# Six homes instead of four for the lots of W2 in a squeeze-expand-gate kernel

## The edit

From the second chunk of phase 2 on, lots go round six homes instead of four. The two new homes are the two buffers of `turned` and two of the three of `packed`, now allocated as one tile each. Lot number i, counted from the second chunk, goes to home i mod 6 and waits until the lot that last used the home has been transposed; the first use of each new home waits for the end of phase 1. GpSimd waits, ahead of half 1, until the last lot of W2 has been transposed. Phase 1 and the first chunk of phase 2 keep four homes. Because six does not divide eight, the loop over chunks of phase 2 on TensorE and the loop over chunks of phase 1 on VectorE are written out instead of being hardware loops.

```diff
+    MORE = 2
-        turned = [sb(f"turned{s}", [P, GC, P]) for s in range(2)]
-        packed = [sb(f"packed{s}", [P, GC, P]) for s in range(PACKED)]
-        raw = [sb(f"raw{s}", [P, LOT * GC, P]) for s in range(RAW)]
+        turned2 = sb("turned", [P, 2 * GC, P])
+        packed2 = sb("packed", [P, 2 * GC, P])
+        turned = [turned2[:, s * GC:(s + 1) * GC, :] for s in range(2)]
+        packed = [packed2[:, s * GC:(s + 1) * GC, :] for s in range(2)] + [sb("packed_third", [P, GC, P])]
+        raw = [sb(f"raw{s}", [P, LOT * GC, P]) for s in range(RAW)] + [turned2, packed2]
...
+        def lot_home(half, phase, j, q):
+            return (LOTS * (j - 1) + q) % (RAW + MORE) if phase == 1 and j > 0 else q % RAW
+        homes = [lot_home(*lot) for lot in all_lots]
+        lot_uses = {lot: homes[:n + 1].count(homes[n]) for n, lot in enumerate(all_lots)}
+        lot_before = {lot: next((all_lots[m] for m in range(n - 1, -1, -1) if homes[m] == homes[n]), None)
+                      for n, lot in enumerate(all_lots)}
...
             def load_lot(half, phase, j, q):
-                if type(j) is int and lots(half, phase, j, q) > RAW or type(j) is not int:
-                    sp.wait_ge(prep_made, items(half, phase, j, LOT * (q - RAW) + LOT - 1))
+                home, before = lot_home(half, phase, j, q), lot_before[half, phase, j, q]
+                if before is not None:
+                    sp.wait_ge(prep_made, items(*before[:3], LOT * before[3] + LOT - 1))
+                if home >= RAW and (j - 1) * LOTS + q < RAW + MORE:
+                    if raw[home] is turned2:
+                        sp.wait_ge(group_made, products(half, 0, LAST_J, LAST_T, LAST_G))
+                    else:
+                        sp.wait_ge(turn_made, turns(half, LAST_J, LAST_T, LAST_G))
...
-                sp.dma_start(raw[q % RAW][:, :, :], src).then_inc(raw_loaded[q % RAW], 16)
+                sp.dma_start(raw[home][:, :, :], src).then_inc(raw_loaded[home], 16)
...
             for half in range(HALVES):
+                if half > 0:
+                    pool.wait_ge(prep_made, items(half - 1, 1, LAST_J, LAST_G))
...
-                                             raw[g // LOT % RAW][:, g % LOT * GC + c, :], ident[:, :])
+                                             raw[lot_home(half, phase, j, g // LOT)][:, g % LOT * GC + c, :], ident[:, :])
...
-                with pe.Fori(0, LAST_J) as k:
+                for k in range(LAST_J):
...
-                with dve.Fori(1, LAST_J) as j:
+                for j in range(1, LAST_J):
```

More of the change, by code:

```diff
@@ L66, in squeeze_expand_gate_kernel @@
         slots = [sb(f"slot{s}", [P, P, C]) for s in range(TILES)]
-        turned = [sb(f"turned{s}", [P, GC, P]) for s in range(2)]
-        packed = [sb(f"packed{s}", [P, GC, P]) for s in range(PACKED)]
-        raw = [sb(f"raw{s}", [P, LOT * GC, P]) for s in range(RAW)]
+        turned2 = sb("turned", [P, 2 * GC, P])
[3 more added lines that the diff above has]
+        raw = [sb(f"raw{s}", [P, LOT * GC, P]) for s in range(RAW)] + [turned2, packed2]
+        assert LOT == 2 and MORE == 2 and PACKED == 3
         ident = sb("ident", [P, P])
@@ L107, in squeeze_expand_gate_kernel @@
         x_loaded = [sem(f"x_loaded{t}") for t in range(TILES)]
-        raw_loaded = [sem(f"raw_loaded{s}") for s in range(RAW)]
+        raw_loaded = [sem(f"raw_loaded{s}") for s in range(RAW + MORE)]
         raw_scaled = sem("raw_scaled")
@@ L166, in scaled2 @@
             return LOTS * k + CHUNKS * LOTS * half + sum(lead_lots(n) for n in range(half + 1)) + q + 1
+        all_lots = [(half, phase, j, q) for half in range(HALVES) for phase in range(2)
+                    for j in range(CHUNKS) for q in range(LOTS)]
+        def lot_home(half, phase, j, q):
[4 more added lines that the diff above has]
+                      for n, lot in enumerate(all_lots)}
+        assert LOTS * (CHUNKS - 1) % (RAW + MORE) == 0
         def spreads(half, j, g):
@@ L247, in scale_lot @@
             def scale_lot(half, phase, j, q, scales):
-                use = (LOTS // RAW) * (CHUNKS * (2 * half + phase)) + q // RAW + 1
-                pool.wait_ge(raw_loaded[q % RAW], (16 * LOTS // RAW) * j + 16 * use)
-                r = raw[q % RAW][:, :, :]
+                home = lot_home(half, phase, j, q)
+                pool.wait_ge(raw_loaded[home], 16 * lot_uses[half, phase, j, q])
+                r = raw[home][:, :, :]
                 nc.gpsimd.tensor_tensor(r, r, scales.unsqueeze(2).to_broadcast([P, LOT * GC, P]),
@@ L574, in scale1 @@
             def scale1(half, j, q):
-                use = (LOTS // RAW) * (CHUNKS * 2 * half) + q // RAW + 1
-                dve.wait_ge(raw_loaded[q % RAW], (16 * LOTS // RAW) * j + 16 * use)
-                r = raw[q % RAW][:, :, :]
+                home = lot_home(half, 0, j, q)
+                dve.wait_ge(raw_loaded[home], 16 * lot_uses[half, 0, j, q])
+                r = raw[home][:, :, :]
                 scales = s1t[:, q * LOT * GC:(q + 1) * LOT * GC]
```

## The computation

```python
h = einsum('bdc,cid->bci', x, W1) + b1          # squeeze D -> I
h = relu((h - m1) * (g1 * rsqrt(v1 + EPS)) + be1)
y = einsum('bci,cdi->bcd', h, W2) + b2          # expand I -> D
y = (y - m2) * (g2 * rsqrt(v2 + EPS)) + be2
return sigmoid(transpose(y, (0, 2, 1)))         # (512, 512, 64)
```

## Baseline

| | |
|---|---|
| time, median of 3 runs | 772.49 us (770.08 to 773.46) |
| the profiled execution's own time | 771.45 us |
| its span | 769.6 us |
| TensorE matmul (PE) busy | 722.4 us, 94% |
| TensorE weight load (PEld) busy | 711.1 us, 92% |
| VectorE (DVE) busy | 528.7 us, 69% |
| ScalarE (ACT) busy | 451.2 us, 59% |
| GpSimd (POOL) busy | 444.1 us, 58% |
| DMA | 202.98 MB, mean 264 GB/s |

### One profiled run, no edit

One profiled execution on the slowest core, in us unless ns is written; L12 is line 12 of the kernel. 1 busy time (PEld: TensorE's weight loads), 2 busy tenths in 40 slices (PEclk: granted clock), 3 DMA queues, 4 the chain that ended last, 5 costly groups with the idle time before them and its releaser, 6 DMA issues.

```text
span 769.6 us, 17059 instructions
## 1 busy us (share of the span) xinstructions
PE 722.4 (94%) x6404; PEld 711.1 (92%) x6404; DVE 528.7 (69%) x744; ACT 451.2 (59%) x678; POOL 444.1 (58%) x330
## 2 busy tenths in 40 slices
PE   2999799999999989999989999999999998999992
PEld 1999799999999989999989999999999998989992
DVE  3579876585567877777667757658556786777772
ACT  1555356456777657575755645645677664656662
POOL 1877587887994151606067778788799315160200
PEclk9999999999999999999999999999999999999997
DMA  9998839779242898989999998977924287898587
GB/s 319 282 294 304 266 137 319 240 250 315 62 133 81 264 311 290 324 293 318 396 382 319 327 399 249 328 230 251 315 63 127 68 297 251 288 312 303 202 337 305
DMA packets 153611, 202.98 MB, mean 264 GB/s; under 512 B 4496, under 2 KB 137168, under 8 KB 137168
## 3 DMA queue, kind: packets, MB, share of 16 engines
q1 hardware_dynamic: 144096, 134.95, 55.0%
q10 hardware_dynamic: 9456, 67.21, 22.1%
HBM read 135.04 MB, written 67.11 MB: 263 GB/s over the span
## 4 chain that ended last, share of the span: by engine, by line
PE 71%; DMA 15%; DVE 7%; issue 2%; POOL 2%; SPq 1%; ACT 1%; POOLq 0%; ACTq 0%; DVEq 0%
PE bank L337 25%; PE bank L351 21%; PE bank L293 12%; PE bank L310 11%; DMA raw<-L_rec_W 10%; DMA slot<-r_x 3%; DVE raw L579 3%; PE bank L320 2%; DMA out<-slot 2%; POOL raw L251 1%; DVE h L570 1%; DVE t2p L683 1%; SPq L208 0%; SPq L181 0%; ACT spread L455 0%
## 5 line engine op out<-in xcount | busy, mean ns | idle before, releaser
L260 POOL COPY packed<-slot 128x512 f32<-128x512 f32 x256 | 316.8, 1252 | 116.0 <-PE bank L293 70.9
L337 PE MATMUL bank<-turned,wt 128*128 128x128 f32 x2048 | 272.0, 276 | 3.5 <-DVE h L570 2.7
L442 ACT ACTIVATE wt<-bank 128x512 f32<-128x512 f32 x256 | 152.0, 597 | 176.4 <-PE bank L310 171.3
L337 PEld LDWEIGHTS bank<-turned,wt 128*128 128x128 f32 x2048 | 249.6, 192 | 4.7 <-issue 3.0
L351 PE MATMUL bank<-wt,h 128*128 128x128 f32 x2048 | 247.0, 275 | 0.0
L351 PEld LDWEIGHTS bank<-wt,h 128*128 128x128 f32 x2048 | 237.7, 192 | 1.6
L251 POOL TENSOR_TENSOR raw<-raw,s2t 128x1024 f32<-128x1024 f32 x64 | 121.0, 1901 | 163.2 <-DMA raw<-L_rec_W 163.2
L570 DVE TENSOR_TENSOR h<-bank,h 128x512 f32<-128x512 f32 x192 | 131.4, 690 | 107.0 <-PE bank L337 107.0
L615 DVE TENSOR_TENSOR slot<-bank,spread 128x512 f32<-128x512 f32 x224 | 154.7, 692 | 65.2 <-PE bank L351 64.9
L437 ACT ACTIVATE turned<-bank 128x512 f32<-128x512 f32 x256 | 152.1, 594 | 74.1 <-PE bank L293 74.0
L310 PE MATMUL bank<-ident,raw 128*128 128x128 f32 x1024 | 156.6, 276 | 15.5 <-POOL raw L251 9.8
(11 more groups left out here) (45 smaller groups left out, 53.3 us busy)
## 6 DMA issues: line engine op xcount, KB each, us to landing
slot<-r_x SPq DMA_DIRECT2D x64, 1024.0 KB, 8.5
raw<-L_rec_W SPq DMA_DIRECT2D x128, 512.0 KB, 7.1
out<-slot ACTq DMA_DIRECT2D x56, 1024.0 KB, 7.5
out<-spread ACTq DMA_DIRECT2D x8, 1024.0 KB, 8.5
spread<-L_rec_b SPq DMA_DIRECT2D x4, 32.0 KB, 6.1
spread<-L_rec_g SPq DMA_DIRECT2D x4, 32.0 KB, 5.8
spread<-L_rec_be SPq DMA_DIRECT2D x4, 32.0 KB, 5.1
spread<-L_rec_m SPq DMA_DIRECT2D x4, 32.0 KB, 4.7
```

The lines of the kernel that those rows point to most:

```text
L260: nc.gpsimd.tensor_copy(packed_of(half, j, t, g)[:, :, :], x_tile(half, t)[:, :, g * GC:(g + 1) * GC].rearrange("p d c -> p c d")).then_in ...
L337: mm = nc.tensor.matmul(mm_bank[g % MM_BANKS][:, c * P:(c + 1) * P], wt_c[:, g * GC + c, :], turned[g % 2][:, c, :], start=True, stop=True)
L442: nc.scalar.activation(wt[:, g * BANK:(g + 1) * BANK], banks[g % len(banks)][:, :], ACT.Copy).then_inc(prep_copied, 1)
```

## Expected

The prediction took TensorE to bound phase 2, stopped there by late weights. It summed -9.8 us of waits, -1.7 us of clock and +1.0 us given back to -10.5 us: 762.0 us, range 757.5 to 768.

## Timing with the edit

New time over old: 0.983, so faster.

The kernel after takes 759.68 us (median of 6 runs, 757.53 to 762.25) against 772.98 us before (6 runs beside them, 770.08 to 778.31): 13.3 us less, a ratio of 0.983 with a 95% interval of 0.980 to 0.985. The profiled execution took 760.07 us, with a span of 758.3 us.

What follows compares the result with a forecast made beforehand.

Steps and rivals of the forecast that it cites:

- All eight waits go, -9.8 us: Phase 2: all eight TensorE waits for GpSimd's scaling vanish because loads issue 6.2 us sooner, against a longest wait of 3.2 us.
- The clock comes back, -1.7 us: Around the largest wait, at 638 us, granted clock was 0.94 and 0.89; the roughly 1.7 us this cost should return.
- Short waits cost only what they last: Phase 2 on TensorE: the sum counted the eight waits as 9.8 us, adding lost clock only for the largest.
- About 1 us of it is given back where half 1's first x arrives: End of half 0: x arrives by chained stores and an 11.95 us load with DMA saturated, returning perhaps 1 us.
- The traffic hardly changes: DMA: releases come at the same moments; only two more lots per half are fetched at phase 2's start, DMA share 0.07.
- Written-out loops might stall TensorE by fetching more instructions: Phase 2, four added chunk bodies: two 3.2 us stalls each, +25.6 us, about 788 us; slower by over 0.5% given 0.05.

## Review

### Why the prediction was right, and which terms were off

The main cause of the 13.3 us is that the loads of W2 are issued earlier against their need, so that TensorE no longer stands still for late lots in phase 2. With only the old, later issue put back into the changed kernel it took 775.16 us beside 772.69 us of the kernel before: no gain is left. The chunk steps (from the first products of one chunk to those of the next) say where the time came from: 122.39 us for three in half 0 and 125.53 us in half 1 became 117.28 us in each.

- **All eight waits go, -9.8 us: right.** The row of TensorE waiting for GpSimd's scaling is gone. The reason given was a lead of 6.2 us, that of two lots, against a longest wait of 3.2 us. The last lot of the second chunk came in fact 9.0 us earlier against its need (1.61 us late before, 7.36 us early after): it is now the second of its burst of loads and lands in about 7.2 us (issued at about 260.1 us, the second of four issues that SyncE made evenly from 257.04 us over 9.67 us, and waited for by GpSimd until 267.3 us) instead of 10.5 us.
- **The clock comes back, -1.7 us: right.** After the wait of 3.2 us in the first chunk step of half 1 the granted clock had been 0.50, the lower level of 1.2 GHz, from 638.78 to 641.81 us; four transposes took 1.11 us there and 0.65 us behind a shorter wait at full clock. That chunk step lost 5.05 us, 1.85 us more than its wait. That there was just one such loss to win back was partly luck: a wait of 2.74 us in phase 1 that every profiled execution has, before and after, cost clock in some and not in others.
- **Short waits cost only what they last: the step that was too small.** The other seven waits add up to 6.6 us, but the five chunk steps that hold them shrank by 8.3 us (2.43 + 1.33 + 1.36 + 1.89 + 1.31). The 1.7 us between, about 0.24 us for each wait, were left out of the sum. Two things in the timeline make up 0.22 us of each. Undisturbed, the transposes begin 0.16 us before the modelled end of the products ahead of them (273.31 us, where these run from 272.42 us for 1.05 us), and a wait that is counted from that end leaves this out. The products behind a wait began 0.72 us after its transposes did instead of 0.66 us. So 9.8 + 1.85 + 1.7 makes the 13.36 us of the six chunk steps, where the sum had 11.5 us.
- **About 1 us of it is given back where half 1's first x arrives: too large.** From the first products of half 0's last chunk to the first products of half 1 the kernel took 34.56 us before and 34.92 us after, 0.36 us given back. With six homes in half 0 alone the kernel took 767.5 us, 5.2 us faster, so its gain survives the boundary.
- **The traffic hardly changes: right.** The kernel moved 203.16 MB instead of 202.98 MB, and all of the difference is instructions fetched, 0.85 MB instead of 0.67 MB. The two extra lots moved in the stretch where DMA had stood at a share of 0.07.
- **Written-out loops might stall TensorE by fetching more instructions: did not happen.** More instructions were indeed fetched, but every chunk step after is within 0.01 us of 39.09 us.

The two missed terms pull the same way (1.9 us of gain left out, 0.6 us of loss too much). Together they are 2.5 us, where the forecast 762.0 us and the measured 759.7 us lie 2.3 us apart; the time lay within the range. That close a fit is partly luck. In the two profiled executions the kernel after took 2.29 us longer up to phase 2, so that only 11.3 us of gain are left there. The time up to phase 2 differs by 3.1 us among the six profiled executions (236.55 to 239.67 us), and not by whether the kernel has the change.

Two homes were more than the kernel needs. With one extra home it took 759.08 us, the same, with one chunk step left that was 0.35 us longer than the others. And with four homes but a quarter of the store bytes in three chunks of each phase 2 it took 757.6 us, lots landing in 4.0 instead of 7.7 us: the homes pay for the landing that the stores stretch.

### What to carry to other kernels

When the busiest engine waits for loads only now and then, compare how late the worst load is with the lead that one more buffer gives: here one lot's turn of 3.1 us against a longest wait of 3.2 us, and one buffer was enough but for 0.35 us in one step. Look also at why the loads take as long as they do: here fewer store bytes did as much as more buffers. Tiles that idle in one phase can be that buffer without any new memory. Measure such a gain by the length of the repeated step before and after, not by the wait row alone: each wait here cost about a quarter of a microsecond beyond itself, and the longest also cost clock.

### What the runs showed of the hardware that was not expected

A load's landing grew within one burst that was mixed with stores: in the kernel before, the last of four lots took 10.5 us against a median of 7.7 us in that stretch, so issuing it two places sooner gained more than the two places (9.0 us against 6.2 us).

The loss of clock is not tied to a place in phase 2, and the length of a wait alone does not decide it. In the kernel before it followed the wait of 3.2 us in the first chunk step of half 1 (44.14 us). With six homes in half 0 alone it followed a wait of 3.06 us in the third step of half 1 (44.25 us; granted clock 0.97 from 680 to 720 us). With the loads held back the granted clock was 0.91 and 0.92 in the two stretches from 270 to 290 us, around a wait of 1.97 us in the first step of half 0 (43.14 us), and 0.83 from 720 to 730 us, around one of 3.2 us; around one of 1.8 us, from 350 to 370 us, it was 1.00.

The same wait can cost clock or not. In phase 1 of half 0 TensorE waits once for 2.74 or 2.75 us in all six profiled executions. From 80 to 100 us the granted clock was 1.00 in three of them (before; loads held back; one extra home) and 0.91, 0.83 and 0.91 in the other three (after; six homes in half 0 alone; fewer bytes stored). What decides between them is not shown.
